# Gates of the second layer's mixture: widened on VectorE and spread by transposes

### What does this kernel compute?

```python
spikes = sigmoid(x @ enc_w + enc_b)
cont = spikes @ s2c_w + s2c_b
rh = relu(cont @ r_w1 + r_b1)
probs = softmax(rh @ r_w2 + r_b2, axis=-1)
topw, topi = top_k(probs, 2)
topw = topw / sum(topw, axis=-1, keepdims=True)
comb = sum(one_hot(topi, 8) * topw[..., None], axis=1)
eh = relu(einsum('nd,edh->neh', cont, e_w1) + e_b1)
eo = einsum('neh,ehd->ned', eh, e_w2) + e_b2
moe_out = einsum('ned,ne->nd', eo, comb)
rates = sigmoid(moe_out @ c2s_w + c2s_b)
dec = sigmoid(rates @ dec_w + dec_b)      # then a layernorm, and the residual
```

### What does the change do?

The turn of the gates, its copy by ScalarE, and the chooser matrix with its load are taken out. For each expert VectorE copies the gates of that expert, repeated over 64 columns for each of the two chunks, into a tile [128 tokens, 4, 128] laid over the normalization's buffers, which are free by then. TensorE spreads by four transposes of 128x128 of that tile. The products of the router's second pair no longer wait for the gates' copy.

```diff
--- before.py
+++ after.py
@@ -317,7 +317,7 @@
         self.core, self.nc, self.src, self.dst = st.core, st.nc, src, dst
         self.square = st.buf("square", [P, NCH, KT, CH]) if square is None else square
         both = st.buf("channel_tiles_added", [P, 2, NCH, CH]) if pairs is None else pairs
-        self.pair, self.pair_square = both[:, 0], both[:, 1]
+        self.both, self.pair, self.pair_square = both, both[:, 0], both[:, 1]
         self.std = st.buf("std", [P, NCH, self.CT])
         self.rstd = st.buf("rstd", [P, NCH, self.CT])
         self.table = st.buf("sqrt_table", [P, 1])
@@ -1901,7 +1901,6 @@
         enc_b, c2s_b, dec_b = st.buf("enc_b", [P, M1]), st.buf("c2s_b", [P, M1]), st.buf("dec_b", [P, KT])
         s2c_b, r_b1, r_b2 = st.buf("s2c_b", [P, 1]), st.buf("r_b1", [P, 1]), st.buf("r_b2", [P, 2 * E])
         e_b1, e_b2 = st.buf("e_b1", [P, E, MH]), st.buf("e_b2", [P, E])
-        chooser = st.buf("gate_rows", [2 * E, E, P])
         order = st.buf("expert_order", [P, E])
         spikes = st.buf("spikes", [P, PAIRS, 2, M1, CH])
         cont = st.buf("cont", [P, PAIRS, CH])
@@ -1911,7 +1910,6 @@
         first = st.buf("first_best", [P, N2, E])
         chosen = st.buf("chosen", [P, N2, E])
         stat = st.buf("stat", [P, N2])
-        gT = st.buf("gatesT", [2 * E, PAIRS, CH])
         gates = st.buf("gates", [P, 2, CH])
         hidden = st.buf("hidden", [P, 2, MH, 2, CH])
         gated = st.buf("gated", [P, CH])
@@ -1919,7 +1917,7 @@
         rates = st.buf("rates", [P, M1, 2, CH])
         first_loads = [(enc_w[:], w["enc_w"].rearrange("(k p) n -> p k n", p=P)), (enc_b[:], w["enc_b"])]
         loads = [(s2c_w[:], w["s2c_w"].rearrange("(k p) n -> p k n", p=P)), (s2c_b[:], w["s2c_b"]), (r_w1[:], w["r_w1"]),
-                 (r_b1[:], w["r_b1"]), (r_w2[:], w["r_w2"]), (chooser[:], w["chooser"]), (order[:], best_first),
+                 (r_b1[:], w["r_b1"]), (r_w2[:], w["r_w2"]), (order[:], best_first),
                  (r_b2[:], w["r_b2"].rearrange("(o e) -> o e", o=1).to_broadcast([P, 2 * E])),
                  (e_b1[:], w["e_b1"]), (e_b2[:], w["e_b2"]), (e_w1[:], w["e_w1"].rearrange("e p n -> p e n")),
                  (e_w2[:], w["e_w2"].rearrange("e (k p) n -> p e k n", p=P)), (c2s_w[:], w["c2s_w"]), (c2s_b[:], w["c2s_b"]),
@@ -1929,13 +1927,15 @@
         cont_done, cont_moved = st.count("cont_done"), st.count("cont_moved")
         router_done, router_moved, logits_done = st.count("router_done"), st.count("router_moved"), st.count("logits_done")
         logits_taken, shifted, exped, weighted = (st.count(k) for k in ("logits_taken", "shifted", "exped", "weighted"))
-        gates_turned, gates_moved = st.count("gates_turned"), st.count("gates_moved")
         banks_done, banks_moved = st.count("banks_done"), st.count("banks_moved")
         y_done, spread, spread_moved = st.count("y_done"), st.count("gates_spread"), st.count("gates_spread_moved")
         added, taken = st.count("expert_added"), st.count("y_taken")
         dec_done, dec_moved = st.count("dec_done"), st.count("dec_moved")
         chain = st.chain("chain")
         xn = core.xn
+        wide = [t.rearrange("p (t e f) -> p t e f", t=CT, e=E)
+                for t in (norm.square[:].rearrange("p c k t -> p (c k t)"), norm.both[:].rearrange("p a c t -> p (a c t)"))]
+        widened = st.count("gates_widened")
 
         RATES_AT, DEC_AT = {1: (0, 1), 2: (2, 3)}, {3: 0, 4: 1, 5: 2, 6: 3}
 
@@ -2001,7 +2001,7 @@
                 def route(q):
                     pe.wait_ge(cont_moved.sem, cont_moved.at(q + 1))
                     if q >= 1:
-                        pe.wait_ge(gates_moved.sem, gates_moved.at(q))
+                        pe.wait_ge(router_moved.sem, router_moved.at(q))
                     nc.tensor.matmul(ps[:, GATE_BANK, :], r_w1[:], cont[:, q, :], start=True, stop=True).then_inc(router_done.sem, 1)
 
                 def logits(q):
@@ -2010,13 +2010,6 @@
                         mm = nc.tensor.matmul(ps[:, CONT_BANK, t * 2 * E:(t + 1) * 2 * E], router[:, q, t * P:(t + 1) * P], r_w2[:],
                                               start=True, stop=True)
                     mm.then_inc(logits_done.sem, 1)
-
-                def turn_gates(q):
-                    pe.wait_ge(weighted.sem, weighted.at(q + 1))
-                    for t in range(CT):
-                        mm = nc.tensor.transpose(ps[0:2 * E, GATE_BANK, t * P:(t + 1) * P],
-                                                 p[:, q, 2 * t:2 * t + 2, :].rearrange("p r e -> p (r e)"), core.ident[:])
-                    mm.then_inc(gates_turned.sem, 1)
 
                 def wait_pair(unit):
                     if unit >= 2:
@@ -2043,11 +2036,12 @@
 
                 def spread_gates(q, e):
                     n = q * E + e
-                    pe.wait_ge(gates_moved.sem, gates_moved.at(q + 1))
+                    pe.wait_ge(widened.sem, widened.at(n + 1))
                     if n >= 1:
                         pe.wait_ge(spread_moved.sem, spread_moved.at(n))
-                    nc.tensor.matmul(ps[:, SPREAD_BANK, :], chooser[:, e, :], gT[:, q, :], start=True, stop=True
-                                     ).then_inc(spread.sem, 1)
+                    for t in range(CT):
+                        mm = nc.tensor.transpose(ps[:, SPREAD_BANK, t * P:(t + 1) * P], wide[q][:, t, e, :], core.ident[:])
+                    mm.then_inc(spread.sem, 1)
 
                 def rate(q, m):
                     unit = rates_unit(q, m)
@@ -2088,7 +2082,6 @@
                 pe.wait_ge(norm.normed.sem, norm.normed.at(NCH))
                 for m in range(MH):
                     expert_hidden(0, 0, m)
-                turn_gates(0)
                 contract(1)
                 expert_hidden(0, 1, 0)
                 route(1)
@@ -2102,8 +2095,6 @@
                         expert_hidden(0, e, m)
                     expert_out(0, e - 1)
                     spread_gates(0, e - 1)
-                    if e == 4:
-                        turn_gates(1)
                 for e in range(E):
                     for m in range(MH):
                         expert_hidden(1, e, m)
@@ -2139,10 +2130,6 @@
                 def exponentiate(q):
                     act.wait_ge(shifted.sem, shifted.at(q + 1))
                     nc.scalar.activation(p[:, q], p[:, q], ACT.Exp).then_inc(exped.sem, 1)
-
-                def move_gates(q):
-                    act.wait_ge(gates_turned.sem, gates_turned.at(q + 1))
-                    nc.scalar.copy(gT[:, q, :], ps[0:2 * E, GATE_BANK, :]).then_inc(gates_moved.sem, 1)
 
                 def squash(q, e, m):
                     unit = hidden_unit(q, e, m)
@@ -2191,7 +2178,6 @@
                 exponentiate(0)
                 for m in range(MH):
                     squash(0, 0, m)
-                move_gates(0)
                 move_cont(1)
                 squash(0, 1, 0)
                 move_router(1)
@@ -2202,8 +2188,6 @@
                     for m in range(MH):
                         squash(0, e, m)
                     move_spread(0, e - 1)
-                    if e == 4:
-                        move_gates(1)
                 for e in range(E):
                     for m in range(MH):
                         squash(1, e, m)
@@ -2262,6 +2246,13 @@
                     total(stat[:], p[:, q])
                     do(nc.vector.reciprocal(stat[:], stat[:]))
                     nc.vector.tensor_tensor(p[:, q], p[:, q], over_experts(stat[:]), ALU.mult).then_inc(weighted.sem, 1)
+
+                def widen(q, e):
+                    if e == 0:
+                        dve.wait_ge(weighted.sem, weighted.at(q + 1))
+                    nc.vector.tensor_copy(wide[q][:, :, e, :].rearrange("p t (r f) -> p t r f", r=2),
+                                          p[:, q, :, e:e + 1].rearrange("p (t r) o -> p t r o", r=2)
+                                          .to_broadcast([P, CT, 2, F])).then_inc(widened.sem, 1)
 
                 def add_expert(q, e):
                     n = q * E + e
@@ -2285,10 +2276,16 @@
                 shift(0)
                 choose(0)
                 shift(1)
+                widen(0, 0)
+                widen(0, 1)
                 add_expert(0, 0)
+                for e in range(2, E):
+                    widen(0, e)
                 choose(1)
                 for e in range(1, E):
                     add_expert(0, e)
+                    widen(1, e - 1)
+                widen(1, E - 1)
                 for e in range(E):
                     add_expert(1, e)
```

### Where does the old version spend its time?

One profiled execution on the slowest core, in us unless ns is written; L12 is line 12 of the kernel. 1 busy time (PEld: TensorE's weight loads), 2 busy tenths in 40 slices (PEclk: granted clock), 3 DMA queues, 4 the chain that ended last, 5 costly groups with the idle time before them and its releaser, 6 DMA issues. The chain is left out here.

```text
span 2526.0 us, 45572 instructions
## 1 busy us (share of the span) xinstructions
PE 2226.5 (88%) x18648; PEld 1629.1 (64%) x18648; DVE 1298.3 (51%) x1668; ACT 1009.4 (40%) x1791; POOL 560.2 (22%) x384
## 2 busy tenths in 40 slices
PE   5899988989887889978888699997899898799995
PEld 3566666667565663333465599996666665699993
DVE  3555536866684962238787422223677586311114
ACT  2566655630353544531165112111566564333331
POOL 1322311030332320011101222222344301222221
PEclk7899998989997989988998799997899998799996
DMA  6999970010000010006102566664000003455543
GB/s 214 319 327 324 334 221 18 1 35 1 26 2 20 2 51 1 1 0 137 33 2 106 184 218 220 217 220 164 3 2 2 18 1 139 149 176 182 188 150 106
DMA packets 209066, 284.85 MB, mean 113 GB/s; under 512 B 18496, under 2 KB 190160, under 8 KB 197216
## 3 DMA queue, kind: packets, MB, share of 16 engines
q1 hardware_dynamic: 201376, 261.48, 32.2%
q0 software_dynamic: 7488, 20.46, 2.4%
HBM read 201.56 MB, written 71.17 MB: 108 GB/s over the span
## 5 line engine op out<-in xcount | busy, mean ns | idle before, releaser
L2500 PE MATMUL psum<-L_ffn_tile_in,L_ffn_first 128*128 128x128 f32 x2964 | 346.7, 276 | 0.0
L2500 PEld LDWEIGHTS psum<-L_ffn_tile_in,L_ffn_first 128*128 128x128 f32 x2964 | 340.4, 193 | 0.1
L2546 PE MATMUL psum<-L_ffn_second,L_ffn_places 128*128 x1092 | 248.8, 379 | 1.2 <-DVE L_ffn_tile_out L2839 0.7
L2546 PEld LDWEIGHTS psum<-L_ffn_second,L_ffn_places 128*128 128x128 f32 x1092 | 201.5, 190 | 26.2 <-issue 2.0
L695 ACT COPY L_xattn_probsT<-psum 77x512 f32<-77x512 f32 x256 | 135.8, 581 | 96.2 <-PE psum L570 96.1
L2458 POOL DMA_INDIRECT L_ffn_out_rows<-L_ffn_tile_out,L_ffn_put_at x78 | 77.2, 989 | 427.9 <-ACT L_ffn_tile_out L2659 224.8
L2652 ACT ACTIVATE L_ffn_places<-psum,L_ffn_first 128x128 f32<-128x128 f32 x312 | 89.4, 370 | 191.9 <-PE psum L2500 191.9
L2839 DVE TENSOR_SCALAR L_ffn_tile_out<-psum,L_ffn_slot 128x256 f32<-128x256 f32 x39 | 18.9, 484 | 248.6 <-PE psum L2546 248.6
L570 PE MATMUL psum<-identity,L_xattn_probs 128*77 128x128 f32 x1024 | 138.4, 279 | 4.9 <-ACT L_xattn_probsT L695 4.9
L1344 POOL TENSOR_TENSOR L_attn_scores<-L_attn_scores,L_attn_max 128x1024 f32<-128x1024 f32 (+1 forms) x32 | 87.8, 2751 | 231.2 <-DVE L_attn_max L1609 231.2
L570 PEld LDWEIGHTS psum<-identity,L_xattn_probs 128*77 128x77 f32 x1024 | 115.0, 148 | 24.5 <-issue 15.8
(11 more groups left out here) (446 smaller groups left out, 4576.7 us busy)
## 6 DMA issues: line engine op xcount, KB each, us to landing
L_ffn_first<-in_L_ffn_first SPq DMA_DIRECT2D x39, 1408.0 KB, 6.1
L_ffn_first<-in_L_ffn_first SPq DMA_DIRECT2D x39, 1028.0 KB, 4.8
rel_scores<-L_attn_by_distance SPq DMA_DIRECT2D x16, 1024.0 KB, 9.5
L_attn_scores<-rel_scores SPq DMA_DIRECT2D x16, 1024.0 KB, 7.6
rel_probs<-L_attn_probs SPq DMA_DIRECT2D x16, 1024.0 KB, 8.6
L_attn_probs_by_distance<-rel_probs SPq DMA_DIRECT2D x16, 1024.0 KB, 7.4
L_attn_lagged<-L_attn_projected SPq DMA_DIRECT2D x64, 140.0 KB, 3.2
rel_scores<-L_attn_by_distance SPq DMA_DIRECT2D x16, 512.0 KB, 8.5
```

The source lines that it names most:

```text
L2500: mm = nc.tensor.matmul(ps[:, bank, o:o + P], first[:, i % W1_BUFS, src[k]:src[k] + P], xT[:, i % 2, k, :], start=(k == 0), stop=(k == KT ...
L2546: mm = nc.tensor.matmul(ps[:, Y_BANK, 0:D], h[:, i % 2, m, :], second[:, bass.ds(e * (MT * D) + m * D, D)], start=(m == 0), stop=(m == MT ...
```

### How fast was the old version?

| | |
|---|---|
| median of 3 runs | 2526.31 us (2524.64 to 2528.68) |
| the profiled execution, its own time | 2527.89 us |
| span of its profile | 2526.0 us |
| mean granted TensorE clock | 0.922 |
| TensorE matmul busy, whole span | 2226.5 us (88%) |
| VectorE busy, whole span | 1298.3 us (51%) |
| ScalarE busy, whole span | 1009.4 us (40%) |
| stretch 996 to 1037 us (18 + 23 us): PE, VectorE, ScalarE busy | 41.0, 15.0, 22.3 us |
| stretch 985 to 996 us: PE busy, granted clock | 10.7 us, 0.82 |

### Did it help?

New time over old: 0.9951, so close to no change.

The changed kernel took 2516.68 us (median of 6 runs, 2511.25 to 2518.24), the kernel before 2529.43 us beside it (median of 6). The ratio is 0.9951, with a 95% interval of 0.9936 to 0.9966: 12.4 us faster, between 8.6 and 16.2 us. Both kernels scatter by some 10 us from run to run, so the rows of the mixture, which repeat to 0.1 us, say more than the whole times.

The account below looks back on a forecast made before the run. The prediction took TensorE to set the time through the mixture. Stop and clock 8.1, spreads 8, second turn 0.5, less 0.3, made 16.3 us off 2526.3: 2510 us, range 2506 to 2517.

Parts of the forecast that it names:

- The stop of TensorE: Before the turn of the first half's gates: without that turn the second contraction starts at once, saving 6.2 us.
- The clock behind the stop: Sixteen contraction products after the idle time: 5.57 us becomes 3.65 us if the clock stays up, 1.9 us saved.
- The spreads: Mixture: four transposes (0.55 us) replace a two-pass chooser product; 0.5 us saved each, 8 us for sixteen, second turn 0.5 more.
- The widening copies: Sixteen new VectorE copies, estimated 0.57 us each; 0 to 1.5 us of stall allowed before the fourth expert's output.
- The sum: Whole kernel: 8.1 + 8 + 0.5 - 0.3 = 16.3 us off 2526.3, so 2510 us.
- The strongest way to slower: Copies near 2.18 us delay the second expert's sum about 10 us, non-overlapping transposes save nothing; near 2530 us, slower chance 0.01.

### Why was the prediction right in its mechanism and too large in its sum?

The main cause of the measured 12.4 us is the mixture in which the change acts, 18.2 us shorter in the trace, in two parts that two kernels show apart: the stop of TensorE with the slow clock behind it (7.5 to 7.7 us) and the cheaper spreads (10.5 to 10.7 us). Some of it is given back behind the mixture, and the prediction had no term for that.

**The stop of TensorE (forecast 6.2 us): right.** The prediction said that the in-order queue meets the turn of the gates before VectorE has chosen, and that the second contraction needs nothing of that wait. The second contraction now starts 6.31 us earlier relative to the first one. With only the wait for the chosen gates put back into the changed kernel, a stop of 5.28 us returned and the mixture grew from 121.4 to 129.1 us. With only the turn moved further back in the kernel before, chooser products kept, the mixture fell from 139.6 to 132.0 us. Four small transposes and their copy, moved in their queues, are thus worth 7.5 us of the 18.2.

**The clock behind the stop (forecast 1.9 us): right.** The sixteen contraction products went from 5.57 to 3.65 us, and the stretch from them to the first expert's output shortened by 1.92 us. The stretch that held the stop and the contraction had a granted clock of 0.79, the same work after ran at 1.00, which is 2.4 GHz.

**The spreads (forecast 0.5 us each, 8.5 with the second turn): right.** A chooser product of two passes held TensorE for 1.06 us; four transposes hold it for 0.59 us, and for 0.50 us ahead of decoding products. The stretch from the first expert's output to the last rate products, which holds all sixteen spreads and the second turn, shortened by 8.72 us. Doubling every spread cost 6.98 us in sixteen spreads, 0.44 each, so each microsecond of spread on TensorE is a microsecond of the mixture.

**The widening copies (forecast 0.57 us each and up to 1.5 us of stall): too dear, without effect.** A copy took 0.42 us, and six in a row 2.11 us. The estimate doubled the time of a copy of half the width (0.29 us), as if all of it grew with the width. The Trainium skill, page "VectorE: DVE Perf Modes", section "Mode 2×_2P — use both read ports for one tensor", says that a copy of fp32 from SBUF can deliver two results per cycle. The rows fit that, but do not show it: 256 elements took 0.29 us and 512 took 0.42 us, so the second 256 cost 0.13 us, near 2 elements per nanosecond, over some 0.16 us that don't grow with the width. This is an estimate from two copies of different pattern; no run varied the width alone. The sums of the second expert came in time, and TensorE's products show no wait for VectorE between the first expert's output and the last.

**The sum (forecast 16.3 us, time 2510 us): the step that failed.** It let every microsecond saved in the mixture reach the end of the program, and so put at nothing, without a reason, what happens to the clock behind the mixture. The mixture itself saved 1.9 us more than forecast, 1.24 us of them in its last rate products, which ran at a granted clock of 1.00 instead of 0.80 (6.93 to 5.69 us). This hid a part of what was given back outside it, and that the measured 2516.68 us still lies at the upper end of the range of 2506 to 2517 us owes something to that luck. The kernel before took 2529.43 us beside it, 3.1 us more than the 2526.3 us from which the sum started. Two things stood against the sum:

- The output norm and the next stage's norm behind the mixture, untouched by the change, took 55.8 instead of 52.2 us at granted clocks of 0.61 and 0.61 instead of 0.66 and 0.77. Four transposes in the second of them took 1.09 us instead of 0.63. This is 3.6 us given back, and it came back in three executions of the changed kernel (55.79, 55.86, 55.35). It is no work of the change: with every spread doubled, and everything else of the change in place, those norms took 53.1 us. With the turn moved in the kernel before they took 53.7 and 54.0 us in two executions, and with the wait put back into the changed kernel 54.7. The granted clock repeats too: in all eight traces it rose to full speed 14.7 us ahead of the first contraction (14.67 to 14.75), and in the three traces of the changed kernel it next fell 138.9 us behind the start of that contraction, within 0.1 us. So what came before the mixture made no difference, and the mixture's own length and stops seem to set which products of the norms meet the slow clock. Why one length meets more of it than another was not found.
- The sum of mixture and norms is 14.6 us, and the runs showed 12.4 (8.6 to 16.2) and, in a later set of runs, 11.6 (7.3 to 15.6). The rest of the span was 2.1 us longer in the trace after, 1.3 us of it ahead of the mixture, where both kernels do the same work; it moved by 3 to 4 us between traces of one kernel. Yet it was 2327.8 to 2334.2 us in three traces with chooser products and 2335.0 to 2340.2 us in five with widened gates. So the widened gates may cost some microseconds outside both stretches; no run shows where, and the cause stays open.

The strongest way to slower that was named, copies of 2.18 us and transposes that don't overlap, did not occur: copies took 0.42 us, and four transposes 0.59 us from start to next start.

**Rule and rows on the clock.** The Trainium skill, page "TensorE: Matmul & The Clock Gate", section "Part 1: The HAM clock gate", says that TensorE's clock has two levels, falls to the lower one after idle time, and that the hardware's window for this runs freely, so that the same kernel meets it differently from run to run. The first half agrees with the rows here: in the stop of 5.28 us the granted clock fell from 1.00 to 0.50 (2.4 to 1.2 GHz), and the contraction behind it took 5.57 us against 3.65 us. The second half fits the whole times: on one chip single executions of the kernel before ran from 2516.03 us at a mean granted clock of 0.927 to 2533.43 us at 0.918. In the norms behind the mixture the rows differ from it: the same kernel got nearly the same clock there each time, with times within 0.5 us, though its mixture began anywhere between 960.6 and 962.3 us.

### What carries over to other kernels?

An instruction that waits for a slow side chain belongs in an in-order queue behind all work that doesn't need it; here moving four small transposes was worth 7.5 us of the mixture, against some 10.6 us for the cheaper spreads, with no new code on VectorE. Price a TensorE step by start to next start in a full queue, and multiply: where the engine has no gaps, the product comes out to a tenth of a microsecond (sixteen times 0.44 us, and 6.98 us measured). Then look behind the stretch that you shorten: stages where TensorE idles run at whatever clock they are granted, and a gain upstream can be partly paid back there.

### What did the runs show of the hardware that was not expected?

- Behind one and the same stop of 5.28 us the granted clock stayed at 0.50 for some 4.8 us more, in the kernel before (984.19 to 989.0 us) as with the wait put back (988.80 to 993.6 us). The sixteen contraction products took 5.57 us in the former and 6.04 us in the latter, as the turn's transposes had filled the first 0.95 us of the slow time in the former.
- Behind one and the same wait of 2.33 us the last rate products ran at a granted clock of 0.76 to 0.80 in all three traces with chooser products (6.93, 7.08, 7.13 us) and of 1.00 in all five with widened gates (5.68 to 5.69 us).
- The time of two norms full of stops was repeatable for one kernel (55.79, 55.86, 55.35 us) and different between kernels that differ only upstream (52.2 to 55.9 us); the clock's changes kept their distance to the mixture's first product within 0.1 us.
- Copies of [128, 512] in fp32 with a repeated source took 0.42 us each, and 0.35 us from start to start in a row of six, while copies of [128, 256] in other stages took 0.28 to 0.29 us.
